# A fused embedding, linear-attention and mixture kernel: patch blocks cut by tokens and samples, and a new order of the front stages

**Trace summary.** The page is one execution under the profiler, slowest core; times in us unless marked ns, Lnnn a source line. Parts: engine busy times, 40 slices in busy tenths (PEclk is TensorE's granted clock), DMA queues, the critical chain, the costliest instruction groups (busy, mean ns, idle before and its releaser), DMA issues.

```text
span 653.7 us, 14469 instructions
## 1 busy us (share of the span) xinstructions
PE 581.7 (89%) x5976; PEld 449.7 (69%) x5976; DVE 395.3 (60%) x964; ACT 259.8 (40%) x510; POOL 242.0 (37%) x277
## 2 busy tenths in 40 slices
PE   3808898989898999999999999999999999999782
PEld 1506676867686887777778777787787877878551
DVE  3755876767667878755647456656475654635531
ACT  2215452525343554332452634435435445243330
POOL 3616362322325154235353343453335335244000
PEclk9757998989997999999999999999999999999987
DMA  8442211000000000000000000000000000000000
GB/s 296 158 137 67 73 53 30 36 9 3 9 2 9 3 1 2 1 3 1 1 2 2 30 3 1 30 2 26 6 2 30 2 20 11 1 31 3 24 7 29
DMA packets 10756, 18.81 MB, mean 29 GB/s; under 512 B 2053, under 2 KB 8117, under 8 KB 10692
## 3 DMA queue, kind: packets, MB, share of 16 engines
q1 hardware_dynamic: 10020, 17.84, 8.2%
q0 software_dynamic: 672, 0.05, 0.2%
HBM read 12.94 MB, written 3.74 MB: 26 GB/s over the span
## 4 chain that ended last, share of the span: by engine, by line
PE 69%; DVE 19%; ACT 4%; issue 3%; DMA 2%; POOL 2%; SPq 1%; ACTq 0%; DVEq 0%; POOLq 0%
PE psA L415 27%; PE psS L470 13%; PE psO L415 8%; PE psO L548 8%; DVE probs L782 4%; PE psN L559 4%; DVE mtop L790 3%; PE psN L566 3%; PE psS L488 2%; ACT xn L699 2%; PE psN L415 2%; POOL gath L1055 1%; DVE stat L762 1%; DVE xvs L833 1%; PE psA L424 1%
## 5 line engine op out<-in xcount | busy, mean ns | idle before, releaser
L1016 POOL TENSOR_SCALAR q_half<-q_full,parity 128x456 f32<-128x456 f32 x64 | 91.4, 1440 | 118.2 <-ACT q_full L648 89.5
L782 DVE TENSOR_TENSOR probs<-psS,mask 114x912 f32<-114x912 f32 x64 | 67.8, 1102 | 20.2 <-PE psS L470 19.8
L790 DVE TENSOR_REDUCE mtop<-psS 114x8 f32<-114x912 f32 x64 | 67.9, 1103 | 17.7 <-PE psS L470 17.7
L470 PE MATMUL psS<-q_half,k_full 32*114 32x228 f32 x1024 | 67.6, 379 | 0.0
L668 ACT ACTIVATE probs<-psS 114x912 f32<-114x912 f32 x64 | 56.1, 929 | 23.1 <-PE psS L470 23.1
L548 PE MATMUL psO<-probs,v_ext 114*32 114x114 f32 x2048 | 65.0, 269 | 0.0
L1016 POOL TENSOR_SCALAR k_half<-k_full,parity 128x456 f32<-128x456 f32 x32 | 45.2, 1423 | 45.7 <-ACT k_full L648 45.7
L682 ACT ACTIVATE avT<-psO 128x456 f32<-128x456 f32 x64 | 35.3, 551 | 62.3 <-PE psO L548 62.3
L847 DVE RECIPROCAL rden<-psN 114x16 f32<-114x16 f32 x32 | 8.2, 256 | 83.2 <-PE psN L559 83.2
L548 PEld LDWEIGHTS psO<-probs,v_ext 114*32 114x32 f32 x2048 | 48.7, 111 | 9.6 <-issue 1.8
L470 PEld LDWEIGHTS psS<-q_half,k_full 32*114 32x114 f32 x1024 | 48.5, 182 | 7.1 <-issue 5.7
(11 more groups left out here) (215 smaller groups left out, 1313.8 us busy)
## 6 DMA issues: line engine op xcount, KB each, us to landing
xin<-in_xin SPq DMA_DIRECT2D x9, 896.0 KB, 4.9
out<-hid SPq DMA_DIRECT2D x8, 308.0 KB
out<-hid SPq DMA_DIRECT2D x8, 148.0 KB
hid<-z SPq DMA_DIRECT2D x24, 36.0 KB
wraw<-in_w_proj SPq DMA_DIRECT2D x2, 384.0 KB, 3.4
rows<-in_rows SPq DMA_DIRECT2D x1, 512.0 KB, 7.5
gath<-in_coeff,idx POOLq DMA_INDIRECT x20, 3.5
lw_q<-in_lw_q SPq DMA_DIRECT2D x1, 256.0 KB, 8.4
```

What stands on the lines that cost most here:

```text
L470: mm = nc.tensor.matmul(psS[0:T, r, 2 * cc * T:2 * (cc + 1) * T].rearrange("p (a t) -> p a t", a=2), full[stays][g % 2][rows, cc, cols], h ...
L782: nc.vector.tensor_tensor(of_pair(probs[s % 2], p), pair(p), mask[:].unsqueeze(1).unsqueeze(1).broadcast_to([T, 2, SLOTS, T]), ALU.mult).t ...
L790: nc.vector.tensor_reduce(mtop[s % 2][:, 2 * p:2 * p + 2], pair(p), AX.X, ALU.max).then_inc(max_done.sem, 1)
L1016: ins = nc.gpsimd.tensor_scalar(half[tensor][g % 2][:, cc, par], full[tensor][g % 2][:, cc], parity[:, par:par + 1], None, ALU.mult)
```

**Timings so far.**

| | before |
|---|---|
| median of three runs | 657.46 us (657.34 to 658.97) |
| profiled execution, its own time | 655.76 us |
| span of the profile | 653.7 us |
| PE busy | 581.7 us (89%) |
| VectorE (DVE) busy | 395.3 us (60%) |
| ScalarE (ACT) busy | 259.8 us (40%) |
| GpSimd (POOL) busy | 242.0 us (37%) |
| chain that ended last | PE 69%, DVE 19%, ACT 4%, issue 3%, DMA 2%, POOL 2% |

**Task.**

```python
h = tok(x)                      # 36 patches of 16x16x3: layernorm, @ W_proj + b, layernorm; cls row; + pos_emb
h = concat([h, txt(x_txt)])     # softmax(coeff[x_txt]) @ (base + lang) * sqrt(256) + 0.1 * lang[2]
h = h + attn(layernorm(h))      # causal LINEAR attention, 16 heads of 16, elu + 1 features
h = h + ffn(layernorm(h))       # softmax attention whose q, k, v, o are main matrix + gated low-rank experts (top 2 of 8)
# x: (32, 3, 96, 96), x_txt: (32, 77); h: (32, 114, 256) f32
```

**Change tried.** A patch block now holds 32 tokens of the four samples of one group, ordered by token, so that one transfer writes it into `hid`; block 0 holds the last four tokens of all 32 samples. The host lays the inputs out accordingly. In the lists EX moves to the next iteration (group i+3) and to the middle of it; EP and ET end PE's list, with EP ahead of ET; EZ moves to the next iteration; ES and EA stand ahead of the text softmax's parts on VectorE, TE at the end of ScalarE's list; LNX goes behind AV's copy and ahead of QK's third; GA goes behind EV on GpSimd. The class row's transfer is issued behind the weight loads.

```diff
--- before.py
+++ after.py
@@ -28,6 +28,7 @@
 GT = G * T
 NG = B // G
 BLOCKS = B * NP // 128
+MAIN = 128 // G
 XIN = 2 * PD + D
 RING = 3
 NB = 4
@@ -92,20 +93,6 @@
     return (0, 1) if g == 0 else (g + 1,)
 
 
-def pieces(blk):
-
-    found = []
-    for b in range(128 * blk // NP, -(-128 * (blk + 1) // NP)):
-        first, last = max(128 * blk, NP * b), min(128 * (blk + 1), NP * (b + 1))
-        found.append((b, first - NP * b, first - 128 * blk, last - first))
-    return found
-
-
-def landed(blk):
-
-    return 16 * sum(len(pieces(n)) for n in range(blk % 2, blk + 1, 2))
-
-
 ITERATIONS = range(-4, 2 * NG + 1)
 PAIRED = ("GA", "TS", "TE", "ET")
 LINEAR_ONLY = ("EP", "ES", "EA", "EZ", "EW", "EV", "PB", "ET", "EX", "TS", "TE", "GA")
@@ -115,24 +102,24 @@
     pe=(
         ("AV", 0, 0), ("S", 0, 1), ("QK", 1, 0), ("TN", 0, 0), ("OUT", -1, 3), ("QK", 1, 1), ("TC", 0, 0),
         ("AV", 0, 1), ("S", 0, 2), ("QK", 1, 2), ("TN", 0, 1), ("OUT", 0, 0), ("QK", 1, 3), ("TC", 0, 1),
-        ("AV", 0, 2), ("S", 0, 3), ("V", 1, 0), ("TN", 0, 2), ("OUT", 0, 1), ("XT", 2), ("ET", 4), ("TC", 0, 2),
-        ("AV", 0, 3), ("S", 1, 0), ("V", 1, 1), ("TN", 0, 3), ("EP", 4), ("OUT", 0, 2), ("EX", 4, 0),
-        ("EX", 4, 1), ("TC", 0, 3),
+        ("EX", 3, 0),
+        ("AV", 0, 2), ("S", 0, 3), ("V", 1, 0), ("TN", 0, 2), ("OUT", 0, 1), ("EX", 3, 1), ("XT", 2), ("TC", 0, 2),
+        ("AV", 0, 3), ("S", 1, 0), ("V", 1, 1), ("TN", 0, 3), ("OUT", 0, 2), ("EP", 4), ("ET", 4), ("TC", 0, 3),
     ),
     act=(
-        ("TE", 4), ("AV", 0, 0), ("QK", 1, 0), ("QK", 1, 1), ("TC", 0, 0),
-        ("AV", 0, 1), ("QK", 1, 2), ("LNX", 2), ("QK", 1, 3), ("TC", 0, 1),
-        ("AV", 0, 2), ("V", 1, 0), ("XT", 2), ("ET", 4), ("TC", 0, 2),
-        ("AV", 0, 3), ("V", 1, 1), ("EX", 4, 0), ("EX", 4, 1), ("TC", 0, 3),
+        ("AV", 0, 0), ("QK", 1, 0), ("QK", 1, 1), ("TC", 0, 0),
+        ("AV", 0, 1), ("LNX", 2), ("QK", 1, 2), ("QK", 1, 3), ("TC", 0, 1), ("EX", 3, 0),
+        ("AV", 0, 2), ("V", 1, 0), ("EX", 3, 1), ("XT", 2), ("TC", 0, 2),
+        ("AV", 0, 3), ("V", 1, 1), ("TE", 4), ("ET", 4), ("TC", 0, 3),
     ),
     dve=(
-        ("TS", 4, 0), ("SX", 0, 1), ("TN", 0, 0), ("OUT", -1, 3), ("QK", 1, 0), ("QK", 1, 1), ("TS", 4, 1),
-        ("SX", 0, 2), ("TN", 0, 1), ("OUT", 0, 0), ("QK", 1, 2), ("QK", 1, 3), ("ES", 4), ("BS", 4),
-        ("SX", 0, 3), ("TN", 0, 2), ("OUT", 0, 1), ("XT", 2),
-        ("SX", 1, 0), ("TN", 0, 3), ("OUT", 0, 2), ("LN", 3), ("EA", 4), ("EZ", 4),
+        ("SX", 0, 1), ("TN", 0, 0), ("OUT", -1, 3), ("QK", 1, 0), ("QK", 1, 1), ("EZ", 3),
+        ("SX", 0, 2), ("TN", 0, 1), ("OUT", 0, 0), ("QK", 1, 2), ("QK", 1, 3), ("ES", 4),
+        ("SX", 0, 3), ("TN", 0, 2), ("OUT", 0, 1), ("XT", 2), ("TS", 4, 0),
+        ("SX", 1, 0), ("TN", 0, 3), ("OUT", 0, 2), ("LN", 3), ("EA", 4), ("TS", 4, 1), ("BS", 4),
     ),
     pool=(
-        ("QM", 1, 0), ("QM", 1, 1), ("EW", 4), ("GA", 6), ("LN", 3), ("EV", 4),
+        ("QM", 1, 0), ("QM", 1, 1), ("EW", 4), ("LN", 3), ("EV", 4), ("GA", 6),
     ),
 )
 MIXTURE_ORDER = dict(
@@ -754,7 +741,7 @@
                 def LN(g):
                     if not is_mixture(g):
                         for blk in blocks_of(g):
-                            dve.wait_ge(z_landed[blk % 2], landed(blk))
+                            dve.wait_ge(z_landed[blk % 2], 16 * (blk // 2 + 1))
                         if g == 0:
                             dve.wait_ge(cls_landed, 16)
                         text_ready.wait(dve, g, 1)
@@ -918,7 +905,7 @@
                         yt_ready.wait(dve, blk, 0)
                         prs_ready.wait(dve, blk, 0)
                         if blk >= 2:
-                            dve.wait_ge(z_landed[blk % 2], landed(blk - 2))
+                            dve.wait_ge(z_landed[blk % 2], 16 * (blk // 2))
                         nc.vector.scalar_tensor_tensor(zb[:], yt[:], prs[:, blk:blk + 1], ybias[:], ALU.mult, ALU.add
                                                        ).then_inc(y_ready.sem, 1)
                         y_ready.wait(dve, blk, 0)
@@ -1125,10 +1112,9 @@
 
                 def place_block(blk):
                     z_ready.wait(sp, blk, 0)
-                    for b, token, first, count in pieces(blk):
-                        at = TXT + 1 + token
-                        sp.dma_start(hid[at:at + count, b], z[blk % 2][first:first + count]
-                                     ).then_inc(z_landed[blk % 2], 16)
+                    first = TXT + 1
+                    to = hid[first + MAIN:T] if blk == 0 else hid[first:first + MAIN, span(blk - 1)]
+                    sp.dma_start(to.rearrange("t b e -> t (b e)"), z[blk % 2][:]).then_inc(z_landed[blk % 2], 16)
 
                 def store(g):
                     res_ready.wait(sp, g, G - 1)
@@ -1149,8 +1135,6 @@
                 for n in "qkv":
                     sp.dma_start(plain["lw_" + n][:], A["lw_" + n]).then_inc(lin_loaded, 16)
                 load_block(2)
-                sp.wait_ge(cls_ready, 1)
-                sp.dma_start(hid[TXT:TXT + 1], cls[:, 0]).then_inc(cls_landed, 16)
                 mixes = 0
                 for n in ("lw_o", "mT_o", "vT_o") + tuple(f"{w}T_{n}" for n in "qkv" for w in "vm"):
                     sp.dma_start(plain[n][:], A[n]).then_inc(mix_loaded, 16)
@@ -1161,6 +1145,8 @@
                     sp.dma_start(t[:], a).then_inc(rest_loaded, 16)
                     rests += 1
                 assert (mixes, rests) == (MIXES, RESTS)
+                sp.wait_ge(cls_ready, 1)
+                sp.dma_start(hid[TXT:TXT + 1], cls[:, 0]).then_inc(cls_landed, 16)
                 for blk in range(BLOCKS):
                     place_block(blk)
                     if blk + RING < BLOCKS:
@@ -1221,9 +1207,14 @@
     def chunks(a):
         return a.reshape(-1, 128, a.shape[-1]).transpose(1, 0, 2)
 
-    patches = given["x"].reshape(B, CH, GRID, PATCH, GRID, PATCH).transpose(0, 2, 4, 3, 5, 1).reshape(BLOCKS, 128, PD)
+    def blocks(a):
+        last = a[:, MAIN:].swapaxes(0, 1).reshape(1, 128, a.shape[-1])
+        main = a[:, :MAIN].reshape(NG, G, MAIN, a.shape[-1]).swapaxes(1, 2).reshape(NG, 128, a.shape[-1])
+        return np.concatenate([last, main])
+
+    patches = blocks(given["x"].reshape(B, CH, GRID, PATCH, GRID, PATCH).transpose(0, 2, 4, 3, 5, 1).reshape(B, NP, PD))
     turned = patches.reshape(BLOCKS, 128, PCH, 128).transpose(0, 3, 2, 1).reshape(BLOCKS, 128, PD)
-    pos = np.tile(given["tok_pos_emb"][0, 1:], (B, 1)).reshape(BLOCKS, 128, D)
+    pos = blocks(np.broadcast_to(given["tok_pos_emb"][0, 1:], (B, NP, D)))
     laid["xin"] = np.concatenate([turned, patches, pos], axis=2)
     laid["w_proj"] = chunks(given["tok_W_proj"])
     laid["cols"] = np.concatenate(
```

**Effect.** Change in run time: -2.4%.

The changed kernel takes 642.45 us (641.61 to 642.83), against 657.58 us for the kernel before beside it: ratio 0.9764, 95% interval 0.9747 to 0.9781, that is 15.1 us less. The profiled execution took 641.61 us, its span is 639.6 us against 653.7, a difference of 14.1. Lines of the changed kernel are 13 lower than those of before (EX is L604, EP and QK are L402, AV is L535). AV is the product of the masked scores with the values, S the scores, QK and V the query, key and value products, OUT the output product; TN and TC transpose the result of AV and its normalised form.

A forecast was written before the change was run, and what follows sets the result against it. TensorE bounds the kernel, its order held up by VectorE in the eight linear iterations. Start-up 11, steady iterations 8 and earlier x 1.5, less 1 for iteration 4, give 19.5 us off 657.5: 638 us, range 630 to 648.

The forecast's parts named there:

- the text product's wait: The text product's second half waits for a bank VectorE reads only after the layer norm: 21.3 us in eight waits.
- The steady iterations: Iterations -1, 1 and 3 lose the text product's 2.52 us wait, scores fall from 1.88 towards 1.04 us: 8 us.
- The even iterations 0 and 2: Even iterations: the text transposes inherit the wait, while the 3.3 us wait in three of them goes: counted 0.
- the transposes would inherit the wait: In even iterations the text transposes would wait for the text softmax behind the layer norm on VectorE.
- Iteration 4, counted as 1 us longer: Iteration 4 gains a text product, costing 1 us.
- the 1.5 us for the earlier x: x, following the first layer norm and estimated near 35 us instead of 48.03, gives 1.5 us.
- Iteration -1, counted at 2 to 3 us: Iteration -1, like 1 and 3, was to save 2 to 3 us as the text product's wait goes.
- about 1.7 us: Share of the text product's waiting put on each of the last six waits.
- The start-up, counted at 11 us: Patch product ahead of text, blocks 0 and 1 in two transfers: first layer norm near 31 us, x near 35.
- the wait of the transposes: In the start-up the text transposes wait on VectorE before the query product may start: 11 us counted, not 13.
- One transfer a block instead of four or five: Start-up: blocks 0 and 1 moved with two transfers, where nine released the first layer norm; within the 11 us.
- The strongest way to slower: Weight loads ahead of class and patch rows keep the first layer norm late, transposes wait longer: 661 us; slower 0.03.

**Why the prediction was right in sum, and which steps missed.**

The prediction said 638 us, 630 to 648, and faster; measured were 642.45 us. The gain of 19.5 us that it summed was 4.4 us too large. That it came so near is in part luck, as two errors offset each other: by its terms about 13.7 us were to be won ahead of iteration 0 (11 in the start-up, a third of 8 in iteration -1) and 5.8 in iterations 0 to 4, while the profiled executions show 4.0 and 9.9.

**The main cause.** What carries the gain are three moves that act together in iterations 0 to 4: the text product leaves the end of TensorE's list, the last step of the patch rows (EZ) leaves VectorE's tail, and the output product goes ahead of the patch product. These three alone, on the kernel before, took 641.68 us against 658.34 (ratio 0.9751), and shortened iterations 0 to 4 by 14.2 us. VectorE's stretch between the output product and the next mask was what held TensorE at the end of an iteration. The changed order shortens that stretch by 1.4 us of EZ, and lets its first part, the layer norm, run beside the 2.75 us of the patch product instead of behind it. That the whole change (ratio 0.9764) gave no more than these three is a loss and a gain that cancel. It also moves the transposes of the text coefficients to the end of TensorE's list, where they wait: its iterations 0 to 4 took 141.55 us, and 136.94 with the transposes and the softmax ahead of them back at their old places. Against that, iteration 0 began 4.0 us earlier.

**That the text product's wait was the loss, and its removal the gain: one of three parts of the mechanism.** The prediction read the 2.5 us waits of the text product for a bank and took away most of them. With that product moved alone the kernel took 656.4 us against 657.67: the wait went to later instructions that need VectorE, up to 3.0 us long. With EZ moved too it took 648.18, and with the output product ahead of the patch product 641.68 (against 658.34 both). TensorE's idle time in iterations 0 to 4 went from 14.45 us to 14.97, 10.0 and 4.56 in these three steps (the 14.97 in one of the longest executions of its kernel, 660.25 us). The prediction does not name the output product's place, and EZ only by leaving it out of what VectorE still has to do. EZ's move and the output product's were not run alone, so their shares hold for this order of adding them. A wait in the profile names the waiter and the last event; how long the engine behind it will still be busy has to be read from that engine's own rows. The Trainium skill (Perfetto Trace Analysis, section Optimization Strategy) says to look for the gaps on the engine in question, find what its semaphore waits for, and make that start sooner or end faster. This case agrees: taking the waiter elsewhere gave 0.2%, letting VectorE start its tail 2.5 us sooner gave 1%.

**The steady iterations, 8 us for iterations -1, 1 and 3 and nothing for the even ones: near in the sum, not step by step.** Iterations 1 and 3 fell by 4.5 and 1.2 us, which is 5.7 where about 5.3 was counted. Iteration 3 gained less than it could: it began at the low clock behind a wait of the transposes, its scores taking 1.88 us instead of 1.04. The even iterations 0 and 2, counted at nothing, fell by 1.3 and 1.6. That the transposes would inherit the wait there held: they waited 3.1 us at the end of both, in place of 2.5 us of the text product and 1.4 us of their own in the middle. With them back in the middle from iteration 0 on the kernel took 637.07 us, 5.4 us less than the change. Iteration 4, counted as 1 us longer, fell by 1.2, all of it TensorE's busy time, at a granted clock of 0.89 before and 1.00 after. No run shows the 1.5 us for the earlier x by itself.

Iteration -1, counted at 2 to 3 us, gained nothing and took 2.2 us more, as told below. It had no such wait to lose. The prediction spread the 21.3 us evenly, as "about 1.7 us" on each of the last six waits; in the kernel before four of them are 2.5 us each, at the end of iterations 0 to 3, and the one at the end of iteration -1 is 0.31 us:

```profile
74.46 0.45 PE L617 MATMUL psA<-bases,coefT 15*77 15x256 f32 x2 [0.31 <-DVE yt L915]
105.25 0.46 PE L617 MATMUL psA<-bases,coefT 15*77 15x256 f32 x2 [2.52 <-DVE yt L915]
```

**The start-up, counted at 11 us: the step that failed.** Iteration 0 began 4.0 us earlier. The order did what was said: the patch product began at 12.76 us instead of 20.38, and with iteration -4 alone put back in the old order, iteration 0 began 5.6 us later. But the first layer norm came at 34.81 us, not near 31. The rows it needs took 7.83 us to land, in part because their transfer was issued right behind an 896 KB load; issued ahead of it they landed in 5.20 us and iteration 0 began 3.7 us sooner. The Trainium skill (DMA: Bandwidth & Descriptors, section Queues, rings and completion order) says that on each DMA engine the descriptors of one queue are taken in the order of its ring; by that, rows issued behind a load are taken behind it, and the two times agree. The first query product began 6.2 us earlier than before (52.64 us instead of 58.83), and 2.2 us of that were lost again in iteration -1. The prediction had counted the wait of the transposes ahead of it, which was 3.09 us at 51.27 us, but not what came behind that: the first two query products took 4.7 us at a granted clock of 0.50, against 2.6 us at 1.00 before.

**One transfer a block instead of four or five: no effect on the time.** With the old blocks in the changed kernel the time was 642.58 us, against 642.45. The prediction counted it within the start-up's sum. The first layer norm hardly moved (35.87 us), since the last rows stand behind a load either way.

**The strongest way to slower** was half real: the transposes did wait longer, 3.1 us in the even iterations where it had been 1.4, but the first layer norm did not stay at its old time.

What the start-up is worth in time shows best between two runs whose iterations 0 to 4 are equally long, 136.94 and 137.24 us: the changed kernel with the transposes back in the middle (637.07 us, 20.6 less than the kernel before beside it; ratio 0.9693, 0.9665 to 0.9721) and the kernel before with the three moves alone (641.68 us, 16.7 less; ratio 0.9751, 0.9732 to 0.9770). The difference is about 4 us, for the start-up's order together with the new blocks and the new places of the later normalisation (LNX) and the gather (GA). What the order of iteration -4 alone is worth stays open: put back, it cost 5.6 us in the trace and 2.5 us in the median, with an interval of 0.9745 to 0.9840 that holds the ratio of the change.

**What to carry to other kernels.**

When an engine waits for another at the end of each round, do not only move the waiter: sum up what the other engine still has to do before the next thing that both need, shorten that, and order the first engine's list so that the work the other waits for comes ahead of the work that can run beside it. A transfer that the next step waits for is better issued ahead of a large load: here its rows landed in 5.20 us instead of 7.83, though the time of the kernel did not clearly follow. After each move, look for who has taken over the wait.

**What the runs showed of the hardware that was not expected.**

A wait of PE of the same length was sometimes followed by a lower clock and sometimes not. In the changed kernel ET's wait of 3.08 us at the end of iteration 0 was followed by an AV of 0.99 us, and that of 3.09 us at the end of iteration 2 by an AV of 1.75 us: the granted clock stood at 1.00 from 97 to 104 us and at 0.50 from 158 to 161 us, that is 2.4 and 1.2 GHz. Where it fell, the AV and scores cost 1.6 us more (1.75 and 1.88 us against 0.99 and 1.04). So a wait's price can be more than its length, and two equal waits in one execution can differ in it; why the clock fell behind the one and not behind the other is not shown.
